# Layer 1's target rows expanded by one-hot products instead of gathered; wider products in layer 3, whole-group scaling in layer 0

**Profile.** The page is one execution under the profiler, slowest core; times in us unless marked ns, Lnnn a source line. Parts: engine busy times, 40 slices in busy tenths (PEclk is TensorE's granted clock), DMA queues, the critical chain, the costliest instruction groups (busy, mean ns, idle before and its releaser), DMA issues. The chain is left out here.

```text
span 5231.9 us, 76334 instructions
## 1 busy us (share of the span) xinstructions
PE 3706.3 (71%) x23857; PEld 2882.3 (55%) x24143; DVE 2989.8 (57%) x7089; ACT 1017.1 (19%) x2350; POOL 2879.3 (55%) x2649
## 2 busy tenths in 40 slices
PE   6685666666678445555555697699998299998894
PEld 5675555555556323333333576588877166665673
DVE  8775555555555713232332677788885555223776
ACT  7684111111110211111111001211110211111002
POOL 0000677777772277777777233777740476663334
PEclk9898776766668755555555799899999586777997
DMA  5132111111112311111111133322222333332235
GB/s 118 57 93 71 35 38 38 37 37 38 37 38 67 127 46 38 38 38 37 38 38 36 47 90 101 104 67 69 70 71 81 138 104 93 98 96 66 76 89 133
DMA packets 364386, 357.82 MB, mean 68 GB/s; under 512 B 168716, under 2 KB 256318, under 8 KB 364022
## 3 DMA queue, kind: packets, MB, share of 16 engines
q1 hardware_dynamic: 226198, 236.58, 15.6%
q0 software_dynamic: 75264, 65.18, 6.1%
q10 hardware_dynamic: 62560, 51.34, 2.9%
HBM read 234.89 MB, written 130.78 MB: 70 GB/s over the span
## 5 line engine op out<-in xcount | busy, mean ns | idle before, releaser
L1023 POOL DMA_INDIRECT edges_got<-x,cols_dst x784 | 793.4, 1012 | 242.6 <-issue 238.5
L1358 POOL DMA_INDIRECT edges_got<-x,cols_src x392 | 409.4, 1044 | 242.7 <-issue 136.8
L1193 POOL DMA_INDIRECT edges_got<-x,cols_dst x392 | 450.5, 1149 | 123.4 <-issue 119.3
L824 POOL TENSOR_TENSOR sums_win<-sums_win,alpha 128x512 f32<-128x512 f32 x196 | 224.8, 1147 | 515.4 <-DMA sums_win<-msgs 515.2
L735 POOL DMA_INDIRECT sorted_src<-edges_moved,edges_place x392 | 437.4, 1116 | 125.5 <-issue 123.6
L1037 PE MATMUL edges_turned<-ident,edges_got 128*128 128x128 f32 x392 | 109.3, 434 | 548.0 <-DMA edges_got<-x,cols_dst 548.0
L935 POOL DMA_INDIRECT edges_got<-y,cols_dst x392 | 399.7, 1020 | 154.8 <-issue 154.5
L1128 DVE TENSOR_TENSOR edges_outs<-edges_sent_p,edge_b 128x256 f32<-128x256 f32 x98 | 41.6, 424 | 720.4 <-PE edges_sent_p L1053 720.4
L642 DVE CUSTOM_DVE_ANT_0 edges_picked<-edges_found,edges_lo_hot 128x256 bf16<-128x256 f32 x392 | 165.1, 421 | 433.3 <-DMA sorted_src<-edges_moved,edges_place 420.5
L865 PEld LDWEIGHTS edges_sums<-edges_win,edges_step_hot 128*128 128x128 f32 x3136 | 386.7, 194 | 29.6 <-issue 6.3
L865 PEld LDWEIGHTS sums_sums<-sums_win,sums_step_hot 128*128 128x128 f32 x3136 | 380.4, 192 | 29.1
(11 more groups left out here) (369 smaller groups left out, 8064.4 us busy)
## 6 DMA issues: line engine op xcount, KB each, us to landing
edges_win<-msgs SPq DMA_DIRECT2D x196, 256.0 KB
sums_win<-msgs SPq DMA_DIRECT2D x196, 256.0 KB
x<-acc ACTq DMA_DIRECT2D x84, 448.0 KB
msgs<-edges_outs SPq DMA_DIRECT2D x294, 128.0 KB
edges_keys<-step_keys SPq DMA_DIRECT2D x98, 256.0 KB
edges_got<-x,cols_dst POOLq DMA_INDIRECT x1176
prepare_xin<-xpad SPq DMA_DIRECT2D x98, 128.0 KB, 2.2
y<-prepare_yw SPq DMA_DIRECT2D x98, 128.0 KB, 1.7
```

The lines of the kernel that those rows point to most:

```text
L824: nc.gpsimd.tensor_tensor(rows, rows, n.alpha[:, bass.ds(e, WIN)].unsqueeze(2).broadcast_to([P, WIN, D]), ALU.mult).then_inc(weighed, 1)
L1023: pool.indirect_dma_start(out=got[:, m, c, end * D:(end + 1) * D], out_offset=None, in_=rows, in_offset=bass.IndirectOffsetOnAxis(ap=n.col ...
L1193: pool.indirect_dma_start(out=got[:, m, c, :], out_offset=None, in_=rows, in_offset=bass.IndirectOffsetOnAxis(ap=n.cols_dst[:, g, 0, c:c + ...
L1358: pool.indirect_dma_start(out=got[:, g % GOT, c, :], out_offset=None, in_=rows, in_offset=bass.IndirectOffsetOnAxis(ap=n.cols_src[:, g, c: ...
```

**Timings so far.**

| what | value |
|---|---|
| time, median of 3 runs | 5275.46 us (5271.4 to 5278.14) |
| the profiled execution: time, span | 5233.57 us, 5231.9 us |
| TensorE busy | 71% of the span |
| VectorE busy | 57% |
| GpSimd busy | 55% |
| ScalarE busy | 19% |
| mean granted TensorE clock | 0.766 of full |
| HBM traffic | 70 GB/s over the span |
| gather instructions of layer 1's first pass | 784, started from 1839.2 to 2870.2 us |
| gather instructions of layer 3's first pass | 392, started from 4161.5 to 4775.1 us |

**Reference program.**

```python
x = _layernorm(x + _L0_gnn_ref(x, edge_index, W, b))          # degree-normalised sum of neighbours
x = _layernorm(x + _L1_gnn_ref(x, src, dst, ...))             # attention, below
x = _layernorm(x + _L2_gnn_ref(x, weight, src, dst, etypes))  # one of 16 matrices per edge
x = _layernorm(x + _L3_gnn_ref(x, W_node, W_rel, attvec, rel_emb, src, dst, rel))

# layer 1, per edge: sent = x[src], recv = x[dst]
edges  = sent @ We_k + We_b
logits = mish(edges @ Ws_k + Ws_b + recv @ Wr_k + Wr_b) @ Wa_k + Wa_b
out[v] = sum over edges with dst v of softmax(logits over those edges) * edges
```

**Modification.** Layer 1's first pass gathers only the source rows. Each edge's target row is now built by a one-hot product per merge step: a window loads its step keys and eight node tiles, VectorE makes the one-hots in float32, TensorE multiplies, VectorE adds the result into `acc` at the edge tile, and ScalarE places four tiles of it beside the gathered rows. `acc` gets its node rows back by a DMA. The first 50 of 98 windows run ahead of the first group, the other 48 one in every second group. TensorE also gets zero products: two after each `turn`, two after each `sent`, and three (sixteen in every 24th) per window. Two banks of the score path become one so that the new tiles fit.

In the same edit layer 3's first pass multiplies all three parts of the relation rows in one product of 195 columns instead of three of 65, sums the parts on VectorE, and loses most of its zero products; layer 0's preparation does its scaling on VectorE by whole groups; the node tables in HBM get 400 instead of 392 tiles per partition, whose new ends are filled with zeros; and the step keys are written out for both orders.

```diff
+ROWS = P * ROOM
+HEAD = WINDOWS // 2 + 1
...
 def node_group(table, g):
...
+def tiles_of(table, first, count):
+    return table.rearrange("(p t) d -> p t d", p=P)[:, bass.ds(first, count), :].rearrange("p t d -> p (t d)")
...
 def rows_of(tile):
...
+            for table in (n.y, n.x1, n.x2, n.x3):
+                sp.dma_start(tiles_of(table, TILES, WIN), zeros[:]).then_inc(filled, 16)
...
-            def scale_rows(g):
-                act.wait_ge(both_made, g + 1)
-                if g >= 4:
-                    act.wait_ge(yw_out[g % 4], 16 * (g // 4))
-                    act.wait_ge(own_made, g - 3)
-                for c in range(G):
-                    last = nc.scalar.activation(yw[:, g % 4, c, :], both_p[g % 3][:, c, 0:D], ACT.Copy,
-                                                scale=n.inv[:, g * G + c:g * G + c + 1])
-                last.then_inc(yw_made, 1)
-            in_turn([(copy_turned, 3), (scale_rows, 5)] + by_group(hist.scalar(act)))
+            in_turn([(copy_turned, 3)] + by_group(hist.scalar(act)))
...
         def _(dve):
...
+            def scale_rows(g):
+                dve.wait_ge(both_made, g + 1)
+                if g >= 4:
+                    dve.wait_ge(yw_out[g % 4], 16 * (g // 4))
+                    dve.wait_ge(rows_added, g - 3)
+                nc.vector.tensor_tensor(yw[:, g % 4], both_p[g % 3][:, :, 0:D], per_node(n.inv, g), ALU.mult).then_inc(yw_made, 1)
             def own_rows(g):
...
+                tiles = slice(g * G, (g + 1) * G)
+                nc.vector.tensor_tensor(n.acc[:, tiles, :], both_p[g % 3][:, :, D:2 * D], per_node(root, g),
+                                        ALU.mult).then_inc(own_made, 1)
+            def add_rows(g):
+                tiles = slice(g * G, (g + 1) * G)
+                dve.wait_ge(own_made, g + 1)
...
-                for c in range(G):
-                    last = nc.vector.scalar_tensor_tensor(
-                        n.acc[:, g * G + c, :], both_p[g % 3][:, c, D:2 * D],
-                        root[:, g * G + c:g * G + c + 1], yw[:, g % 4, c, :], ALU.mult, ALU.add)
-                last.then_inc(own_made, 1)
-            in_turn([(own_rows, 6)] + by_group(hist.vector(dve)))
+                nc.vector.tensor_tensor(n.acc[:, tiles, :], n.acc[:, tiles, :], yw[:, g % 4], ALU.add).then_inc(rows_added, 1)
+            in_turn([(scale_rows, 5), (own_rows, 5), (add_rows, 6)] + by_group(hist.vector(dve)))
+            dve.wait_ge(rows_added, NG)
...
+        near = sb("near", [P, NEAR, WIN, D])
+        keys = sb("keys", [P, NEAR, WIN * P], BF16)
+        node_hot = sb("node_hot", [P, 2, WIN * P])
...
-        z_p = [ps(f"z_p{m}", [P, E]) for m in range(2)]
+        z_p = ps("z_p", [P, E])
...
-        score_p = [ps(f"score_p{m}", [P, G]) for m in range(2)]
+        score_p = ps("score_p", [P, 2, G])
+        spread = [ps(f"spread{m}", [P, WIN, D]) for m in range(2)]
...
+        by_two = lambda stage, ahead: lambda g: stage(g // 2 + ahead) if g % 2 == 0 and g // 2 + ahead < WINDOWS else None
...
         def _(sp):
...
+            first = sp.alloc_register(f"{name}_first_sp")
+            def load_near(w):
+                m = w % NEAR
+                if w >= NEAR:
+                    sp.wait_ge(spread_made, w - NEAR + 1)
+                sp.dma_start(keys[:, m], n.step_keys[w * WIN:(w + 1) * WIN, :].rearrange("s e -> (s e)").unsqueeze(0)
+                             .broadcast_to([P, WIN * P])).then_inc(near_in[m], 16)
+                sp.load(first, n.firsts[0:1, 1, w:w + 1])
+                v = sp.snap(first, min_val=0, max_val=TILES - 1)
+                sp.dma_start(rows_of(near[:, m]), tiles_of(rows, v, WIN)).then_inc(near_in[m], 16)
+            def restore(g):
+                sp.wait_ge(placed, g + 1)
+                sp.dma_start(rows_of(n.acc[:, g * G:(g + 1) * G, :]), tiles_of(rows, g * G, G)).then_inc(restored, 16)
             def store_rows(g):
...
-            in_turn([(store_rows, 4)])
+            for w in range(HEAD + NEAR - 1):
+                load_near(w)
+            in_turn([(by_two(lambda w: load_near(w), HEAD + NEAR - 1), 0), (restore, 2), (store_rows, 5)])
+            sp.wait_ge(restored, 16 * NG)
...
         def _(pool):
...
-            last_row = pool.to_reg(PAD - 1)
+            last_row = pool.to_reg(ROWS - 1)
...
             def gather(g):
...
-                for end in range(2):
-                    for c in range(G):
-                        pool.indirect_dma_start(
-                            out=got[:, m, c, end * D:(end + 1) * D], out_offset=None, in_=rows,
-                            in_offset=bass.IndirectOffsetOnAxis(ap=n.cols_dst[:, g, end, c:c + 1], axis=0),
-                            bounds_check=last_row, oob_is_err=False).then_inc(gathered[m], 16)
+                for c in range(G):
+                    pool.indirect_dma_start(
+                        out=got[:, m, c, 0:D], out_offset=None, in_=rows,
+                        in_offset=bass.IndirectOffsetOnAxis(ap=n.cols_dst[:, g, 0, c:c + 1], axis=0),
+                        bounds_check=last_row, oob_is_err=False).then_inc(gathered[m], 16)
...
         def _(pe):
...
+            regs = [pe.alloc_register(f"{name}_slot{i}") for i in range(2 * WIN)]
+            done = [0]
+            def expand(w):
+                done[0] = w + 1
+                pe.load(regs, n.slots[0:1, w, :])
+                at = [pe.snap(reg, min_val=0, max_val=(WIN - 1) * D) for reg in regs]
+                if w >= 2:
+                    pe.wait_ge(spread_added, w - 1)
+                rouse(pe, n, rows_of(spread[w % 2]), AWAKE if w % 24 == 0 else 1 + STIR)
+                pe.wait_ge(near_in[w % NEAR], 32 * (w // NEAR + 1))
+                pe.wait_ge(node_hots_made, w + 1)
+                for i in range(WIN):
+                    mm = pe.matmul(rows_of(spread[w % 2])[:, bass.ds(at[i], D)], lhsT=node_hot[:, w % 2, i * P:(i + 1) * P],
+                                   rhs=rows_of(near[:, w % NEAR])[:, bass.ds(at[WIN + i], D)], start=False, stop=False,
+                                   skip_group_check=True)
+                mm.then_inc(spread_made, 1)
+            def stir(times):
+                w = done[0]
+                if w < WINDOWS:
+                    if w >= 2:
+                        pe.wait_ge(spread_added, w - 1)
+                    rouse(pe, n, rows_of(spread[w % 2]), times)
             def turn(g):
...
-                pe.wait_ge(gathered[g % GOT], 128 * (g // GOT + 1))
+                pe.wait_ge(gathered[g % GOT], 64 * (g // GOT + 1))
+                pe.wait_ge(placed, g + 1)
...
+                stir(2)
...
             def preact(g):
...
-                if g >= 4:
-                    pe.wait_ge(z_copied, g // 2 - 1)
-                pe.matmul(z_p[g // 2 % 2][half(g), :], lhsT=n.score_w[:], rhs=feat[:, g % 2], start=True,
+                if g >= 2:
+                    pe.wait_ge(z_copied, g // 2)
+                pe.matmul(z_p[half(g), :], lhsT=n.score_w[:], rhs=feat[:, g % 2], start=True,
...
+                stir(2)
...
             def score(g):
...
-                if g >= 2:
-                    pe.wait_ge(score_copied, g - 1)
+                if g >= 1:
+                    pe.wait_ge(score_copied, g)
...
-                    mm = pe.matmul(score_p[g % 2][:, c:c + 1], lhsT=t[half(g), g // 2 % 2, c * P:(c + 1) * P],
+                    mm = pe.matmul(score_p[:, g % 2, c:c + 1], lhsT=t[half(g), g // 2 % 2, c * P:(c + 1) * P],
...
-            in_turn([(turn, 1), (preact, 2), (sent, 2), (score, 7)])
+            for w in range(HEAD):
+                expand(w)
+            in_turn([(by_two(expand, HEAD), 0), (turn, 2), (preact, 3), (sent, 3), (score, 8)])
...
         def _(act):
...
+            def place(g):
+                act.wait_ge(spread_added, need(g) + 1)
+                if g >= GOT:
+                    act.wait_ge(turns_made, g - GOT + 1)
+                nc.scalar.copy(got[:, g % GOT, :, D:P], n.acc[:, g * G:(g + 1) * G, :]).then_inc(placed, 1)
             def copies(g):
...
             def copy_score(g):
...
-                nc.scalar.activation(n.score[:, g * G:(g + 1) * G], score_p[g % 2][:], ACT.Identity,
+                nc.scalar.activation(n.score[:, g * G:(g + 1) * G], score_p[:, g % 2], ACT.Identity,
...
-            in_turn([(copies, 1), (pairs(add_bias), 2), (pairs(exp_z), 3), (pairs(denominator), 4), (copy_score, 7)])
+            in_turn([(place, 1), (copies, 2), (pairs(add_bias), 3), (pairs(exp_z), 4), (pairs(denominator), 5), (copy_score, 8)])
...
         def _(dve):
...
+            first = dve.alloc_register(f"{name}_first_dve")
+            def node_hots(w):
+                if w >= WINDOWS:
+                    return
+                dve.wait_ge(near_in[w % NEAR], 32 * (w // NEAR + 1))
+                if w >= 2:
+                    dve.wait_ge(spread_made, w - 1)
+                nc.vector.tensor_scalar(node_hot[:, w % 2], keys[:, w % NEAR], n.part[:, 0:1], None,
```

(123 more changed lines are left out.)

**Outcome.** New time over old: 0.9106, so faster.

The kernel takes 4799.07 us (median of 4 runs, 4795.34 to 4817.93) against 5273.92 us (median of 4 runs) before: a ratio of 0.9106, with a 95% interval of 0.9081 to 0.9131. That is 475 us less, and 0.9 us under the lower end of the range that was forecast; as a ratio of 0.9106 on the 5275.46 us that the forecast started from, it is 4803.8 us, just inside. Of all the runs told of here one, of the kernel with three gathers of four and half of the zero products, took 4849.63 us at a lower mean clock than its others (0.798 against 0.813 and 0.814) and is left out of that kernel's median.

The account below looks back on a forecast made before the run. GpSimd's gathers were taken to bound layer 1's first pass. From 5275 us, minus 265 (that pass), 80 (layer 3) and 5 (layer 0's preparation), plus 10 (keys and zero fills), gave about 4930 us, range 4800 to 5050.

Parts of the forecast that it names:

- 784 gathers filled layer 1's pass: Layer 1's first pass: GpSimd's 784 gathers fill its 1042 us at 1.32 us each; halved to 392, their floor is 518 us.
- fifty windows ahead cost 158 us: Layer 1's first pass: fifty windows of step products run before the first group, putting 158 us on the path.
- 15 us put down for fill and drain: Layer 1's first pass: 15 us allowed for fill and drain within a pass of some 775 us.
- TensorE's work beside the groups: Layer 1's first pass: 5.7 to 6.4 us a group against GpSimd's 5.3, so TensorE takes over narrowly, about 600 us.
- The old work of a group: Layer 1's first pass: TensorE's 5.75 us a group at clock 0.53 becomes some 3.2 us at the higher clock.
- half a window: Layer 1's first pass: step products add half a window to each group on TensorE, 1.6 us.
- The window's price of 3.16 us: Layer 1's step products: 3.16 us a window, from layer 1's weighted sums, 310 us at clock 0.97.
- the clock would hold: Layer 1's first pass: the zero products likely hold a higher TensorE clock than the old 0.53.
- The way named to the slow side: Layer 1's first pass: clock stays 0.53, about 10.3 us a group, pass about 1180 us, kernel 5330 us; chance of slower 0.05.
- The preparation of layer 0: Layer 0's preparation: gains perhaps 5 us.
- The 10 us charged for key writes and zero fills: Keys written for the first order and the zero fills: cost about 10 us.
- layer 3 gives 80 us and pays with a lower clock: Layer 3's first pass: of GpSimd's 105.9 us waiting for TensorE, 80 come back, the rest lost to a lower clock.

**Why the prediction was right in direction and too small.**

Forecast were 4930 us, 345 less than before; measured were 4799.07 us, 475 less. The main cause of the measured gain is that layer 1's first pass was bound by GpSimd's gathers and that half of them are gone. With this pass alone put back, the kernel took 5137.84 us against 4799.07 us: 339 of the 475 us. That the gathers bound the old pass is read from its trace, since no run took gathers alone out of it: they follow each other 1.32 us apart all through its 1042 us, and TensorE sat idle for 548.0 us of them, waiting for rows (1830 to 2900 us by line):

```profile
L1037 PE MATMUL edges_turned<-ident,edges_got 128*128 128x128 f32 x392 | 109.3, 434 | 548.0 <-DMA edges_got<-x,cols_dst 548.0
```

Layer 3's pass put back alone gave 4883.61 us, 84.5 us. The other 51 us have to cover the preparation of layer 0 (34 us by the traces, no run alone) and what the kernel before differs by from one time to the next (medians of 5254.98 to 5273.92 us). Below, a turn is TensorE's transposing of a group's gathered rows, the first of its work on a group; a window is eight merge steps' products; zero products are matmuls of a zero matrix, issued to hold the clock.

- **That 784 gathers filled layer 1's pass, 1.32 us each, was right.** With half of them TensorE takes over: with a quarter of the remaining gathers left out, first turn to last turn stayed at 541.9 us, and with one zero product instead of two at each place beside the groups it fell to 514.8 us with all gathers and to 514.7 us with three of four. TensorE's own queue is the pace; in the timeline its items follow each other without a gap.
- **That fifty windows ahead cost 158 us was right in size.** The first turn came 173 us after the first gather in the trace of after, and 161 us after it in four other runs in which this stretch is the same and had a clock of 0.98 to 0.99; in the trace of after it was 0.89, and 0.66 from 1850 to 1900 us. Of the 15 us put down for fill and drain nothing showed: 173 and 542 us make up the 715 us from the first gather to the last turn.
- **The step that failed most was the size of TensorE's work beside the groups: about 600 us forecast, 542 us measured.** The old work of a group was put at 3.2 us and is 3.48 (0.47 + 1.00 + 1.03 + 0.98 us from start to start of turn, pre-activation, message and score); four zero products were put at 0.8 to 1.8 us and are 1.06 (0.53 us a pair); half a window was put at 1.6 us and is 1.2 (2.39 us a window, three zero products included). These make 5.74 us a group. The forecast's terms add up to 5.6 to 6.6 us, given as "5.7 to 6.4", and about 600 us takes 6.1. Another 15 us went because the first and last groups lack some of these items: 97 full steps would be 557 us. The window's price of 3.16 us was the length of the weighted sums' pass by its 98 windows. In it TensorE was busy for 267 of 310 us only, and that work was not step products alone (2960 to 3270 us of the trace of before, by line):

```profile
L865 PE MATMUL sums_sums<-sums_win,sums_step_hot 128*128 x1528 | 180.8, 271 | 0.0
L794 PE MATMUL sums_sums<-zero_b 128*128 128x512 bf16 x399 | 103.0, 380 | 18.7 <-issue 13.1 <-DVE sums_step_hot L831 1.1 <-POOL sums_win L824 0.8
```

  So 3.16 us held waits and some four zero products a window; beside groups that keep TensorE busy only its own work counts. Some 74 us of the miss lie in this pass by the medians (339 against 265), 54 by the traces.
- **That the clock would hold was right, and it takes the zero products.** Without them the clock was 0.50 ahead of the groups and 0.70 beside them, and the kernel 72 us slower. The way named to the slow side, a clock of 0.53 in spite of the zero products with 10.3 us a group, did not come about, and no run tests it. The nearest is the kernel without them: where its clock was 0.50 a group took 7.9 us, against 5.75 and 2.8, or 8.6 us, by the forecast's terms for the same work. (With those terms that way ends at 5338 us and not at 5330, and its windows ahead were left at the price for the higher clock.)
- **The preparation of layer 0 was put at 5 us and gave about 36.** This step was not read from any row. Its histogram products start from 187.8 to 460.8 us before and from 188.8 to 425.4 us after, a stretch 36.3 us shorter, and layer 0's first gather comes at 538.45 us before and at 501.3 to 506.4 us in the seven traces with the new preparation. In the trace of before VectorE waited there for ScalarE's rows, tile by tile; the first two rows are of before, 140 to 538 us, the others of after, 188 to 432 us, all by line:

```profile
L517 ACT ACTIVATE prepare_yw<-prepare_both_p,inv 128x64 f32<-128x64 f32 x392 | 88.7, 304 | 0.1
...
L535 DVE SCALAR_TENSOR_TENSOR acc<-prepare_both_p,prepare_root,prepare_yw 128x64 f32<-128x64 f32 x392 | 84.1, 277 | 75.1 <-ACT prepare_yw L517 75.0
```

```profile
L537 DVE TENSOR_TENSOR prepare_yw<-prepare_both_p,inv 128x256 f32<-128x256 f32 x98 | 41.6, 424 | 15.9 <-PE prepare_both_p L576 12.5
L548 DVE TENSOR_TENSOR acc<-acc,prepare_yw 128x256 f32<-128x256 f32 x98 | 40.6, 415 | 0.0
L541 DVE TENSOR_TENSOR acc<-prepare_both_p,prepare_root 128x256 f32<-128x256 f32 x98 | 40.6, 414 | 0.0
```

  VectorE's share went from 84.1 us and 75.0 us of waiting to 122.8 us and 15.9 us: 20 us less on VectorE, and ScalarE's 88.7 us are gone. TensorE's time shows where the 36.3 us went: its waits there for ScalarE's one-hots fell from 56.8 to 15.8 us, by 41 us, while its own work took 4 us more. No run took this part back alone; it is read from the traces.
- **The 10 us charged for key writes and zero fills were nearer 2:** the first histogram product came 1.0 us later, and layer 0's first gather 34.1 us earlier where the last histogram product came 35.3 us earlier.
- **That layer 3 gives 80 us and pays with a lower clock was right:** 84.5 us by the medians, 65 by the traces of before and after, 76 by the trace of the kernel with the old pass put back. The clock fell from 0.75 to 0.50, and GpSimd's waits for TensorE fell from 105.9 to 37.5 us all the same. That the lost zero products lowered the clock is not shown by a run that changes them alone.

What stays open is why the medians of the kernel before lie at 5255 to 5274 us while its profiled execution took 5233.57; its runs spread from 5224.84 to 5286.64 us, and only the profiled one shows where its time goes. The old layer 3 pass, 614 us in the trace of before and 624 in that of the kernel with this pass put back, may be a part of it.

**What to carry to other kernels.**

When half of a pass's limiting work goes, price the next engine by the sum of its own instructions from start to start, at the clock that it will have, and not by the length of another pass in which it also waited and had other work. To see which of two nearly level engines sets a stretch, take work from each alone: a quarter of the gathers changed nothing and half of the zero products beside the groups took off 27 us of it, although the profile had both engines without waits. Zero products are worth their time only as long as the clock falls without them, and they are themselves work on the engine that sets the pace. Read every part of a diff against its waits, since the one that was not read here was worth 36 us.

**What the runs showed of the hardware.**

A gather's time depends on what VectorE runs as it starts. Between 2000 and 2120 us of the trace after the change, 20 of the 22 gathers that overlapped a node one-hot (bf16 keys to float32) took over 1.03 us, against 11 of the 64 others, nine of which ran beside a scalar_tensor_tensor with two inputs from on-chip memory (L1215, 1.38 to 1.46 us); in the run that gathered three tiles of four it was 11 of 11 against none of 52. The 20 gathers that ran beside the long reciprocal alone all took 0.99 to 1.00 us. GpSimd's and VectorE's timelines around one window (start, length, engine, line):

```profile
2198.41 1.53 POOL L1065 DMA_INDIRECT edges_got<-x,cols_dst  x1 [0.30 <-issue]
2200.25 1.08 POOL L1065 DMA_INDIRECT edges_got<-x,cols_dst  x1 [0.30 <-issue]
2201.64 1.00 POOL L1065 DMA_INDIRECT edges_got<-x,cols_dst  x1 [0.30 <-issue]
```

```profile
2198.45 0.62 DVE L1220 TENSOR_TENSOR edges_t<-edges_t,edges_z 128x512 f32<-128x512 f32 x1
2199.11 0.69 DVE L1223 TENSOR_TENSOR edges_t<-edges_t,edges_u 128x512 f32<-128x512 f32 x1
2199.72 0.75 DVE L1190 TENSOR_SCALAR edges_node_hot<-edges_keys,part 128x1024 f32<-128x1024 bf16 x1
```

The gather of 1.53 us ran beside two products of two tiles and the start of the one-hot, that of 1.00 us beside none of these. But to run beside them is not enough: with half of the zero products 38 gathers met the one-hot and both products, and their median was 1.00 us. What counts is the gather's start. In the stretches of groups of the change and of the runs with three gathers of four and with half of the zero products (1985 to 2480, 2500 and 2480 us), 343 gathers had one of five VectorE operations running in their first 0.1 us (the one-hot, the two products, the scalar_tensor_tensor, or the tensor_scalar ahead of the reciprocal), and 258 of them took over 1.03 us; of the 639 others none did, though 228 of these met such an operation later. The Trainium skill, "SBUF — State Buffer", section "SBUF: two separate sides", says that GpSimd and VectorE hold one pair of ports by an exclusive lock when VectorE runs in a two-port mode, or with two inputs from SBUF against a GpSimd instruction that reads SBUF. The traces agree as far as they go: gathers that start beside such operations take up to 1.54 us, those beside the reciprocal alone or beside nothing 0.99 to 1.01 us. Which mode an operation ran in, and who held the ports, no row shows.

The clock did not follow TensorE's busy share: it was 0.50, the lower of its two levels (1.2 of 2.4 GHz), in the 197 us of windows ahead without zero products, with TensorE busy 188 us of them, and 0.50 in layer 3's pass with 550 of 567 us busy, but 1.00 beside the groups of layer 1 with four zero products each. With two zero products a group instead of four it dipped twice, to 0.86 and 0.87 in slices of 50 us in which the profile shows TensorE busy throughout.
